# Batch norm's shift in a graph network's second node pass: from TensorE bias matmuls to ScalarE, VectorE and GpSimd operands

### What is the reference?

```python
def elu(x):
    return jnp.where(x > 0, x, jnp.expm1(x))

def batchnorm_train(x, gamma, beta):
    mean = jnp.mean(x, axis=0)
    var = jnp.mean((x - mean) ** 2, axis=0)
    return gamma * (x - mean) * jax.lax.rsqrt(var + BN_EPS) + beta
...
z = jnp.concatenate([x, agg], axis=1)
return elu(batchnorm_train(z @ W2 + b2, g2, be2))
...
x = _layernorm(x + _L2_gnn_ref(x, ...), axis=-1)
x = _layernorm(x + _L3_gnn_ref(x, ...), axis=-1)   # agg @ W.T + b
```

### What was edited?

The shift is no longer put into PSUM. The product starts its own accumulation, so PSUM holds y - shift. ScalarE's Exp takes the shift as its per-partition bias. VectorE's max takes -shift (`low2`) as its limit in place of 0, so max(y - shift, -shift) = max(y, 0) - shift; the missing shift comes back through x^T, to which GpSimd adds it in a pass of its own per group (`p2_shift`, 128 x 896 values into scratch tiles 2 and 3) two groups ahead of its multiply. VectorE's min step reads that tile in place of x^T. Ahead of the pass, the matmul that turns the shift into a row, its split into three bf16 parts and their trip through DRAM (`load_bias`) are left out, and one VectorE operation makes `low2`. ScalarE's copy of x^T waits for GpSimd's add of two groups before.

```diff
@@ -126,7 +126,7 @@
 
 
         x2_dram = dram("x2_dram", (NG + 4, P, G * D))
-        parts_dram = dram("parts_dram", (3, 3, D), bf16)
+        parts_dram = dram("parts_dram", (2, 3, D), bf16)
         lookup_dram = dram("lookup_dram", (NPAD, 2))
         table = [dram("sums0", (EPAD, CW))] + [dram(f"sums{n}", (EPAD, D)) for n in (1, 2, 3)]
         xdT_dram, zdT_dram = dram("xdT_dram", (EG, P, G * P)), dram("zdT_dram", (EG, P, G * P))
@@ -150,6 +150,7 @@
         bn1c, bn2c = sb("bn1c", [P, 2]), sb("bn2c", [P, 2])
         S1, S2 = sb("S1", [P, EG]), sb("S2", [P, EG])
         bnw = sb("bnw", [P, 6])
+        low2 = sb("low2", [P, 1])[:, :]
         bias3 = sb("bias3", [3, D], bf16)
         b3parts = sb("b3parts", [3, D], bf16)
         ones3 = sb("ones3", [3, P], bf16)
@@ -310,7 +311,7 @@
         d2_x, d2_p, d2_st = [sem("d2_x0"), sem("d2_x1")], [sem("d2_p0"), sem("d2_p1")], [sem("d2_stored0"), sem("d2_stored1")]
         gram_sums = sem("gram_sums")
         p2 = {k: step("p2_" + k, 1 if k in ("T", "v", "t", "r7", "s", "o") else 0)
-              for k in ("T", "xT", "mm", "exp", "v", "t", "r4", "r7", "sq", "ln", "sd", "w", "lnw", "rho", "s", "o")}
+              for k in ("T", "xT", "mm", "exp", "xb", "v", "t", "r4", "r7", "sq", "ln", "sd", "w", "lnw", "rho", "s", "o")}
 
         p2_x, p2_st = [sem("p2_x0"), sem("p2_x1")], [sem("p2_stored0"), sem("p2_stored1")]
         d3_l = [sem("d3_sums0"), sem("d3_sums1")]
@@ -532,7 +533,6 @@
             sp.wait_ge(d2_st[0], 16 * EG // 2)
             sp.wait_ge(d2_st[1], 16 * EG // 2)
             bn_done2.passed(sp)
-            load_bias(2, parts, bias3)
             for u in (0, 1):
                 sp.dma_start(WK[:, u, :], x2_dram[u, :, :]).then_inc(p2_x[u], 16)
             with sp.Fori(0, EG // 2) as i:
@@ -663,6 +663,13 @@
                 pool.tensor_tensor(GS[:, u, :, 0:D], scratch(10 + u), pn[:, u, 4, :].unsqueeze(2).broadcast_to([P, G, D]), ALU.mult)\
                     .then_inc(p2["o"].sem, 1)
 
+            def p2_shift(q, u):
+
+                wait(pool, p2["v"], p2["v"].prev2(q))
+                wait(pool, p2["xT"], p2["xT"].done(q))
+                hold(pool)
+                pool.tensor_scalar(scratch(2 + u), scratch(6 + u), bn2c[:, 1:2], None, ALU.add).then_inc(p2["xb"].sem, 1)
+
             pool.sem_inc(p2["o"].sem, 1)
             wait(pool, s4["zs"], s4["zs"].prev(EG))
             wait(pool, d2["sq"], d2["sq"].prev(EG))
@@ -672,12 +679,16 @@
                     wait(pool, ag["mmP"], ag["mmP"].prev(q + 3 * EG))
                     hold(pool)
                     pool.tensor_copy(scratch(EQF), EQ[:, span(q), :]).then_inc(ag["eqf"].sem, 1)
+            p2_shift(0, 0)
+            p2_shift(1, 1)
             with pool.Fori(0, EG // 2) as i:
                 for u in (0, 1):
+                    p2_shift(i * 2 + (2 + u), u)
                     p2_out(i * 2 + u, i, u)
             scatter_boundary(3, D)
             with pool.Fori(0, (NG - EG) // 2) as i:
                 for u in (0, 1):
+                    p2_shift(i * 2 + (EG + 2 + u), u)
                     p2_out(i * 2 + (EG + u), i + EG // 2, u)
 
             pool.wait_ge(p2_st[0], 16 * NG // 2)
@@ -948,8 +959,7 @@
             mm(pY[:, 0:1], w2a[:, :], GM[:, D:D + 1], start=True, stop=True)
             mm(pY[:, 1:2], GP, ones[:, 0:1], start=True, stop=True).then_inc(gr_q.sem, 1)
             bn_t[1].passed(pe)
-            mm(pX[:, 0:D], ones[:, :], SCD, start=True, stop=True)
-            mm(pY[0:1, 0:D], bn2c[:, 1:2], ident[:, :], start=True, stop=True).then_inc(bn_b[1].sem, 1)
+            mm(pX[:, 0:D], ones[:, :], SCD, start=True, stop=True).then_inc(bn_b[1].sem, 1)
             bn_done[1].passed(pe)
 
             def p2_transpose(q, h, u):
@@ -963,10 +973,7 @@
                 wait(pe, p2["xT"], p2["xT"].done(q))
                 z = p2_z[u]
                 for a, b in ((0, 4), (4, G)):
-                    mm(z[:, a * P:b * P].rearrange("f (k n) -> f k n", n=P), bias3[0:3, :],
-                       ones3[0:3, :].unsqueeze(1).broadcast_to([3, b - a, P]), start=True, stop=False, skip_group_check=True)
-                for a, b in ((0, 4), (4, G)):
-                    last = mm(z[:, a * P:b * P], w2s[:, :], WK[:, 6 + u, a * P:b * P], start=False, stop=True, skip_group_check=True)
+                    last = mm(z[:, a * P:b * P], w2s[:, :], WK[:, 6 + u, a * P:b * P], start=True, stop=True)
                 last.then_inc(p2["mm"].sem, 1)
 
             def p2_centre(q, u):
@@ -998,7 +1005,6 @@
 
             h_rows(0, 0)
             each_group(pe, loop_h)
-            pe.wait_ge(bias_l, 48)
             p2_transpose(0, 0, 0)
             p2_transpose(1, 0, 1)
             p2_product(0, 0)
@@ -1353,7 +1359,7 @@
             def p2_exp(q, u):
                 wait(act, p2["r7"], p2["r7"].prev2(q))
                 wait(act, p2["mm"], p2["mm"].done(q))
-                A(scratch(4 + u), tiles(p2_z[u]), ACT.Exp).then_inc(p2["exp"].sem, 1)
+                A(scratch(4 + u), tiles(p2_z[u]), ACT.Exp, bias=bn2c[:, 1:2]).then_inc(p2["exp"].sem, 1)
 
             def p2_square(q, u):
                 wait(act, p2["w"], p2["w"].prev(q))
@@ -1379,9 +1385,10 @@
             def p2_keep(q, u):
                 wait(act, p2["v"], p2["v"].prev2(q))
                 wait(act, p2["T"], p2["T"].prev(q + 1))
+                if not isinstance(q, int) or q > 1:
+                    wait(act, p2["xb"], p2["xb"].prev(q - 1))
                 A(scratch(6 + u), tiles(p2_z[u]), ACT.Copy).then_inc(p2["xT"].sem, 1)
 
-            act.wait_ge(bias_st, 48)
             p2_keep(0, 0)
             p2_keep(1, 1)
             p2_exp(0, 0)
@@ -1844,7 +1851,7 @@
             dve.sem_inc(bn_t[1].sem, 1)
             bn_b[1].passed(dve)
             link(tt(w2s[:, :], w2a[:, :], pX[:, 0:D], ALU.mult))
-            split(pY[0:1, 0:D], parts)
+            link(ts(low2, bn2c[:, 1:2], -1.0, None, ALU.mult))
             dve.sem_inc(bn_done[1].sem, 1)
 
             def elu_sum(st, q, exp_, high, x_T):
@@ -1877,12 +1884,13 @@
 
             def p2_low(q, u):
                 wait(dve, p2["exp"], p2["exp"].done(q))
-                stt(out=scratch(4 + u), in0=scratch(4 + u), scalar=1.0, in1=scratch(6 + u), op0=ALU.min, op1=ALU.add)\
+                wait(dve, p2["xb"], p2["xb"].done(q))
+                stt(out=scratch(4 + u), in0=scratch(4 + u), scalar=1.0, in1=scratch(2 + u), op0=ALU.min, op1=ALU.add)\
                     .then_inc(p2["v"].sem, 1)
 
             def p2_high(q, u):
                 wait(dve, p2["v"], p2["v"].done(q))
-                stt(out=scratch(4 + u), in0=tiles(p2_z[u]), scalar=0.0, in1=scratch(4 + u), op0=ALU.max, op1=ALU.add).then_inc(p2["t"].sem, 1)
+                stt(out=scratch(4 + u), in0=tiles(p2_z[u]), scalar=low2, in1=scratch(4 + u), op0=ALU.max, op1=ALU.add).then_inc(p2["t"].sem, 1)
 
             def p2_var(q, u):
                 wait(dve, p2["sd"], p2["sd"].done(q))
```

### What did one profiled run look like?

How to read it: one execution, slowest core, us unless ns; L and a number is a source line. 1 busy time by engine, 2 the same in 40 slices (tenths; PEclk the granted TensorE clock), 3 DMA queues, 4 the chain that set the end, 5 groups by cost and what they waited for, 6 DMA issues and landing times. The chain is left out here.

```text
span 1908.3 us, 33216 instructions
## 1 busy us (share of the span) xinstructions
PE 1304.7 (68%) x7732; PEld 1045.7 (55%) x7732; DVE 1164.8 (61%) x4362; ACT 1069.4 (56%) x4475; POOL 839.0 (44%) x856
## 2 busy tenths in 40 slices
PE   3775556877477636676666747567999899997420
PEld 1343445776367534454555635446878688886420
DVE  5764656655467747876788832225557677776750
ACT  0431544766377825544667622227867677777970
POOL 4673674000655335553665245540123233332775
PEclk9987766988677968887789777888999899998565
DMA  3112454444689747764465578882269555554221
GB/s 87 43 48 57 141 145 116 140 142 128 68 143 154 143 103 122 147 120 110 127 175 166 155 130 157 142 132 68 77 214 309 157 153 154 154 153 133 87 81 38
DMA packets 265274, 244.20 MB, mean 128 GB/s; under 512 B 21129, under 2 KB 228118, under 8 KB 265226
## 3 DMA queue, kind: packets, MB, share of 16 engines
q1 hardware_dynamic: 243146, 205.85, 35.3%
q0 software_dynamic: 22080, 37.82, 18.0%
HBM read 145.88 MB, written 98.98 MB: 128 GB/s over the span
## 5 line engine op out<-in xcount | busy, mean ns | idle before, releaser
L595 POOL DMA_INDIRECT GS<-sums,IX x294 | 287.2, 977 | 117.4 <-issue 85.8
L595 POOL DMA_INDIRECT GS<-in_x,IX x196 | 200.4, 1023 | 75.9 <-issue 53.1
L663 POOL TENSOR_TENSOR GS<-WK,pn 128x896 f32<-128x896 f32 x56 | 113.7, 2030 | 235.3 <-ACT pn L1377 235.3
L1049 ACT ACTIVATE WK<-WK 128x128 f32<-128x128 f32 x490 | 144.0, 295 | 51.6 <-issue 24.8
L1049 ACT ACTIVATE WK<-pX 128x128 f32<-128x128 f32 x350 | 91.1, 290 | 72.9 <-PE pX L759 52.1
L759 PEld LDWEIGHTS pX<-wM,WK 128*128 128x128 f32 x700 | 112.5, 251 | 25.3 <-issue 25.3
L688 POOL DMA_INDIRECT out<-YS,OUTI x98 | 103.8, 1059 | 50.3 <-issue 28.6
L759 PE MATMUL pX<-wM,WK 128*128 128x128 f32 x700 | 124.2, 347 | 0.0
L595 POOL DMA_INDIRECT GS<-lookup_dram,IX x98 | 94.6, 965 | 39.5 <-issue 28.4
L625 POOL DMA_INDIRECT sums<-LR,REPI x4 | 4.0, 1007 | 245.2 <-issue 163.8
L765 PE MATMUL acc<-XM 128*128 128x129 f32 x392 | 63.7, 327 | 62.8 <-DVE XM L1603 62.5
(11 more groups left out here) (365 smaller groups left out, 4113.9 us busy)
## 6 DMA issues: line engine op xcount, KB each, us to landing
WK<-x_dram SPq DMA_DIRECT2D x60, 448.0 KB, 4.0
WK<-in_xT SPq DMA_DIRECT2D x58, 448.0 KB, 5.5
out<-GS SPq DMA_DIRECT2D x56, 448.0 KB, 3.2
sums<-PT SPq DMA_DIRECT2D x42, 448.0 KB, 3.0
x_dram<-XM SPq DMA_DIRECT2D x32, 448.0 KB, 4.8
x_dram<-WK SPq DMA_DIRECT2D x28, 448.0 KB
WK<-sums SPq DMA_DIRECT2D x28, 448.0 KB, 11.4
sums<-PT SPq DMA_DIRECT2D x14, 462.0 KB, 4.0
```

Of the source, the lines that this page charges most:

```text
L595: pool.indirect_dma_start(GS[:, u, k, 0:width], None, rows_of, bass.IndirectOffsetOnAxis(ap=IX[:, u, k:k + 1], axis=0)).then_inc(gathered[ ...
L663: pool.tensor_tensor(GS[:, u, :, 0:D], scratch(10 + u), pn[:, u, 4, :].unsqueeze(2).broadcast_to([P, G, D]), ALU.mult)\
L1049: last = A(junk[:, k, 0:D], src_t[:, k, :], ACT.Square, accum_out=ss[:, k:k + 1])
```

### What were the times without the change?

| | |
|---|---|
| time, median of 3 runs | 1902.74 us (1901.32 to 1902.84) |
| the profiled execution | 1910.05 us, span 1908.3 us |
| mean granted TensorE clock | 0.825 of full speed |
| busy time of TensorE matmul | 1304.7 us (68%) |
| busy time of VectorE | 1164.8 us (61%) |
| busy time of ScalarE | 1069.4 us (56%) |
| busy time of GpSimd | 839.0 us (44%) |

### What was expected?

TensorE was taken to set the pace of the second node pass. 19 us from 42 groups, 4 us from the first fourteen and 1.5 us before the pass made 24.5 us less: 1878.5 us, between 1873 and 1889 us.

### Faster or slower?

The edit saved 1.4% of the run time.

The changed kernel takes 1874.70 us (median of 4 runs, 1868.97 to 1880.87) against 1902.03 us (4 runs, 1896.69 to 1902.84) of the kernel before: 27.3 us less. The ratio is 0.9863, 95% interval 0.9826 to 0.99. The span of the profiled execution is 1874.0 us, 34.3 us less than before; 5.2 us of that lie ahead of anything that was changed (the profiled execution of the kernel before was one of 1910.05 us).

What follows compares the result with a forecast made beforehand.

Steps and rivals of the forecast that it cites:

- the steady groups: Second node pass: 42 groups, each 0.45 us shorter, 19 us in all.
- the first fourteen: First fourteen groups of the pass, beside two more loads: 0.3 us shorter each, 4 us in all.
- the start: Before the pass: VectorE's five-step split and its wait for the shift's transposing matmul go, about 1.5 us.
- The gain of a group: Each 5.96 us group of seven tiles: the product starts where the two bias matmuls started, 0.45 us less.
- DMA floor: First fourteen groups: DMA engines at 0.94, scaled to a floor of 0.94 x 5.96 = 5.6 us a group.
- The room on the other engines: At 5.5 us a group ScalarE and VectorE idle about 1 us; GpSimd's add fits at a multiply's price, 2.08 us.
- The way to a slower kernel: GpSimd's add takes 4.5 us, add plus multiply at 6.6 us become the period: about 1936 us; slower chance 0.05.
- The tail: After the pass: it starts when the last group ends, so it moves with it; no size given.
- Exp's bias: In each group, the bias operand lengthens ScalarE's Exp a little, inside that engine's idle time; no size given.

### Why the prediction came out as it did

The main cause: in this pass TensorE is the engine that every group waits for, and the change takes two matmuls out of its order of work. Each group became shorter by what they had cost, from 5.96 to 5.40 us. With only those two matmuls put back into the changed kernel, all else of the change kept, the group was 5.96 us again, the way from the first to the last product 346.64 us against 320.60 us (346.24 us before), and the kernel took 1901.95 us (1905.52 us for the kernel before in the same set of runs) against 1874.70 us. The forecast of 1878.5 us, in a range of 1873 to 1889 us, named this mechanism; several of its sizes were off. Its three terms came to 24.5 us (19 for the steady groups, 4 for the first fourteen, 1.5 for the start); the profiles show 28.2 us, more in each of them. That the total came out within 4 us says little by itself: the four runs of the changed kernel lie 12 us apart.

- **The gain of a group was forecast at 0.45 us**, from the 0.47 us between the start of the bias product and the start of the real product. Without load waits it is 5.965 - 5.397 = 0.57 us (means of 40 groups, in the kernel before and in the changed kernel with GpSimd's add left out). The timelines show the missing 0.1 us at the seams: from the first centring matmul to the first matmul of the next product it is 3.04 us (1603.75 to 1606.79) and was 3.11 us to the bias product (1603.28 to 1606.39), and from product to transposes 1.58 us (from 1601.40) instead of 1.61 us (from 1600.90). The rows of the transposes and of the first centring matmul, before and then after:

```profile
1602.51 0.93 PE L959 MATMUL pY<-ident,WK 128*128 128x128 f32 x7
...
1603.28 0.39 PE L977 MATMUL pZ<-Cm,WK 128*128 128x128 f32 x2
```

```profile
1602.98 0.93 PE L969 MATMUL pY<-ident,WK 128*128 128x128 f32 x7
...
1603.75 0.39 PE L984 MATMUL pZ<-Cm,WK 128*128 128x128 f32 x2
```

  Why the seams are shorter is shown by no run.
- **Some of it was given back, which the forecast did not have.** The 40 intervals between products behind group 14's boundary average 5.43 us, because seven of them take 5.58 or 5.59 us (and one 5.50 us). There TensorE waits for a load of x; the waits of the kernel before from 1500 to 1700 us have no such row. The waits of the changed kernel, 1500 to 1700 us (who waited for whom: total, times, longest):

```profile
POOL GS L663 <- DVE WK L1905: 21.0, 38, 0.8
...
PEld acc L969 <- DMA WK<-x_dram: 8.0, 18, 0.6
...
PEld pY L969 <- DMA WK<-x_dram: 5.3, 15, 0.4
```

  The sync engine issues in order: the load of x stands behind the store of a group that GpSimd's multiply must finish first (multiply done at 1603.12, store issued at 1603.31, load at 1604.23 us). Most of its room went with the shorter group: from a load's issue to the transposes that read it were at least 6.07 us before, and 4.36 to 4.65 us in the changed kernel without GpSimd's add, while a load takes about 3.9 us to land. The add takes another 0.3 us (4.04 to 4.32 us), as the multiply, the store and with them the load come later beside it. Without the add these waits are gone from 1500 to 1690 us and every interval there is 5.39 or 5.40 us. The 13.3 us of the two rows of load waits are not the loss: in a group of 5.39 us the weight loads stand idle for 0.35 us at the same place without a load wait. The cost is 1.4 us in 40 groups, because the load still lands almost in time.
- **The first fourteen groups, beside the loads of the edge pass's rows, were forecast to gain 0.3 us each, held by a DMA floor of 5.6 us.** They gained 0.42 us (5.97 to 5.55 us), with the DMA engines at 0.99. With those loads left out they took 5.42 us. The limit was right, the floor 0.05 us too high, and the 0.3 us less than the 0.36 us that the floor leaves; the floor came from scaling the 0.94 share of the slower groups. Not forecast was that the two intervals between products at the boundary behind them, after group 14, grew by 0.88 us, to 21.38 us; without the edge loads they took 19.77 us.
- **The start was forecast at 1.5 us.** With the shift's transposing matmul, its split into three bf16 parts and their trip through DRAM left out of the kernel before, and nothing else changed, the way from batch norm's scaling to the first product was 2.26 us shorter. In the timelines before and after, 1.24 us come from the split (VectorE's weight product to ScalarE's table load, 1.80 to 0.56 us) and 0.82 us from VectorE's shorter wait ahead of the weight product (1.46 to 0.64 us), which the 1.5 us had held only in small part.
- **The room on the other engines was misjudged, without harm to the sum.** The forecast was that ScalarE and VectorE would still idle about 1 us a group, and that GpSimd's add costs no more than its multiply, 2.08 us. The add took 2.54 us on average, and the multiply grew to 2.36 us. VectorE's busy time rose to 37.62 of 40 us, which leaves it about 0.3 us a group; ScalarE's rose to 34.59 us, which leaves about 0.7 us. VectorE and GpSimd now have little left: GpSimd works 4.9 of 5.4 us.
- **The way to a slower kernel** asked for a GpSimd add of 4.5 us. It is a little over half of that, and both GpSimd passes fit into a group.
- **The tail**, forecast to move with the last group, took 169.31 us behind the last product instead of 170.19 us.
- **Exp's bias**, taken to lengthen it a little, made it 0.09 us longer (918 to 1010 ns mean); VectorE's max with -shift as its limit went from 1.09 to 1.15 us. The Trainium skill, page "ScalarE: Activation LUTs", section "What ACT_TABLE_LOAD costs", states about 93 ns for each operand with one value per partition; by it the estimate for Exp would be the same 0.09 us, and the trace agrees with 92 ns.

The other 5 us that the two profiles differ by lie ahead of all changed work: the scaling of the identity by batch norm's scale starts anywhere from 1288.3 to 1295.1 us in the profiles of the two kernels and of the four variants.

### What carries over to other kernels?

When one engine's fixed order of work repeats without a gap, price a removal by the distance between the same instruction in two neighbouring groups with and without it, and look at the seams on both sides as well as at the removed piece. Then ask which in-order queue stands behind the engines that get the work: here the sync engine's next load stood behind a store that waits for GpSimd, the shorter group and GpSimd's added work used up its room, and TensorE's busy time, 40.00 of 40 us before and after, did not show it; the waits of its weight loads did. The room is used up by this move: after the change VectorE and GpSimd are 0.9 busy, and by these shares a next removal of this kind would meet them, which was not tried.

### What was unexpected of the hardware?

Small VectorE steps that read only SBUF stood still while GpSimd's add began. The timeline of the changed kernel, two groups:

```profile
1597.67 0.29 DVE L1897 TENSOR_SCALAR pn<-pn,kc 128x7 f32<-128x7 f32 x1 [0.29 <-ACT pn L1376]
1597.71 2.56 POOL L671 TENSOR_SCALAR WK<-WK,bn2c 128x896 f32<-128x896 f32 x1
1597.87 0.16 DVE L1898 SCALAR_TENSOR_TENSOR pn<-pZ,pn 128x7 f32<-128x7 f32 x1
...
1598.06 0.71 DVE L1900 TENSOR_TENSOR pn<-pn 128x7 f32<-128x7 f32 x1
...
1603.07 1.06 DVE L1897 TENSOR_SCALAR pn<-pn,kc 128x7 f32<-128x7 f32 x1 [0.30 <-ACT pn L1376]
```

L1900, 0.17 us by itself, ran until 1598.77, which is 1.06 us after the add's start; in the next group L1897 met the add, which began at 1603.11, and ended 1.02 us after that. L1897 was held in seven of 36 groups from 1500 to 1700 us, all of them with its start 34 to 39 ns ahead of the add's; in the others it began 40 ns or more ahead and ran through in 0.29 to 0.32 us, as at 1597.67. L1898, which reads one input from PSUM, was not held. With the bias matmuls put back into the changed kernel the same steps came 1.07 us after the add's start, or later, and took 0.29 and 0.17 us, though the add was still running. On average L1897 went from 292 to 442 ns and L1900 from 167 to 642 ns, and with the add left out they are back at 292 and 167 ns.

It works the other way too. GpSimd's multiply took 1.69 us with VectorE idle beside it (at 1470.86 us of the changed kernel), 2.08 us where VectorE's min step, with two SBUF inputs, covered 0.54 us of it (before, 1604.85), and 2.40 us where it covered 0.86 us (after, 1600.72). The min step itself took 1.08 us both times.

The Trainium skill, page "GPSIMD Engine Reference", section "8. Key points", states that GpSimd shares its SBUF interfaces with VectorE and contends with VectorE instructions that have two SBUF inputs or run in a two-port mode. The trace agrees for L1900 and for the multiply beside the min step, which has two SBUF inputs, and for L1898, which has one and is not held; whether L1897, with one tensor input, runs in a two-port mode is shown by no row. Why the hold ends about 1.05 us after the add's start, and not with the add, was not tried.
